# Token stage of a language-model tower: tables centred once, two norms joined, squares on ScalarE, row pairs unrolled in a pipeline

## What was changed

The compound table is centred over its 64 columns before it is split, so that z comes out with zero mean and norm 1 needs no sum and no centring. Norms 2 and 3 become one scaling: the norm of a norm has mean zero and the variance v/(v+eps), so that the factor is (v(1+eps) + eps^2)^-0.5. Squares and the multiplications by the inverse roots go to ScalarE (the latter as eight activations of 128 x 64 each, with a scale per partition). All loops are unrolled, the pairs run as a pipeline with buffers of their own (two of each, three of z, four of the token numbers), VectorE, ScalarE and GpSimd working on different pairs in one turn, and the tile of result numbers is loaded to 4 rows of partitions instead of 64, the rest being set to zero once. The other stages are as before. The core of the diff:

```diff
-        set_up = sem("set_up")
-        wsum_ready = sem("wsum_ready")
-        scale_ready = sem("scale_ready")
-        weff_ready = sem("weff_ready")
-        tables_ready = sem("tables_ready")
-        table_split = sem("table_split")
...
-               ("id_transition", 3, 0, 64), ("id_result", 3, 64, 64)]
+               ("id_transition", 3, 0, 64), ("id_result", 3, 64, 4)]
...
+            for i in range(-2, PAIRS + 1):
+                if i + 2 + IDS_RING < PAIRS:
+                    sp.wait_ge(hot_ready, i + 3)
+                    load_ids(i + 2 + IDS_RING)
+                if i >= 1:
+                    keep_h(i - 1)
...
+            def root_z(p):
+                k = p % 2
+                pool.wait_ge(total_z_ready, p + 1)
+                if p >= 2:
+                    pool.wait_ge(zn_ready, p - 1)
+                nc.gpsimd.tensor_scalar(rstd_z[k][:], total_z[k][:], 1.0 / D, EPS, ALU.mult, ALU.add).then_inc(root_z_step, 1)
+                pool.wait_ge(root_z_step, p + 1)
...
+            def root_h(p):
+                k = p % 2
+                pool.wait_ge(total_h_ready, p + 1)
+                if p >= 2:
+                    pool.wait_ge(xs_ready, p - 1)
+                nc.gpsimd.tensor_scalar(rstd_h[k][:], total_h[k][:], (1.0 + EPS) / D, EPS * EPS, ALU.mult, ALU.add).then_inc(root_h_step, 1)
+                pool.wait_ge(root_h_step, p + 1)
+                nc.gpsimd.tensor_tensor(rstd_h[k][:], rstd_h[k][:], half[:], ALU.pow).then_inc(rstd_h_ready, 1)
+            def finish(p):
+                x = pair_of(X, p)
+                pool.wait_ge(xs_ready, p + 1)
+                nc.gpsimd.tensor_tensor(x, xs[p % 2][:], vec(2), ALU.mult).then_inc(x_scaled, 1)
+                pool.wait_ge(x_scaled, p + 1)
+                nc.gpsimd.tensor_tensor(x, x, vec(3), ALU.add).then_inc(x_done, 1)
+            for i in range(PAIRS + 2):
+                if i >= 2:
+                    root_h(i - 2)
+                if i < PAIRS:
+                    root_z(i)
+                if i >= 2:
+                    finish(i - 2)
+        @block.scalar
+        def _(act):
+            def square_z(p):
+                act.wait_ge(z_ready, p + 1)
+                if p >= 2:
+                    act.wait_ge(total_z_ready, p - 1)
+                nc.scalar.activation(sq_z[p % 2][:], z[p % Z_RING][:], ACT.Square).then_inc(sq_z_ready, 1)
+            def normalise_z(p):
+                k = p % 2
+                act.wait_ge(rstd_z_ready, p + 1)
+                if p >= 2:
+                    act.wait_ge(h_ready, p - 1)
+                for m in range(NT):
+                    last = nc.scalar.activation(zn[k][:, m, :], z[p % Z_RING][:, m, :], ACT.Identity, scale=rstd_z[k][:, m:m + 1])
+                last.then_inc(zn_ready, 1)
+            def square_h(p):
+                act.wait_ge(cen_ready, p + 1)
+                if p >= 2:
+                    act.wait_ge(total_h_ready, p - 1)
+                nc.scalar.activation(sq_h[p % 2][:], cen[p % 2][:], ACT.Square).then_inc(sq_h_ready, 1)
+            def normalise_h(p):
+                k = p % 2
+                act.wait_ge(rstd_h_ready, p + 1)
+                if p >= 2:
+                    act.wait_ge(x_scaled, p - 1)
+                for m in range(NT):
+                    last = nc.scalar.activation(xs[k][:, m, :], cen[k][:, m, :], ACT.Identity, scale=rstd_h[k][:, m:m + 1])
+                last.then_inc(xs_ready, 1)
+            square_z(0)
+            for i in range(PAIRS + 2):
+                if 1 <= i <= PAIRS:
+                    normalise_z(i - 1)
+                if i >= 2:
+                    normalise_h(i - 2)
+                if 1 <= i <= PAIRS:
+                    square_h(i - 1)
+                if i + 1 < PAIRS:
+                    square_z(i + 1)
...
+            def one_hot(p, tiles):
+                if tiles[0] == 0:
+                    dve.wait_ge(ids_loaded[p % IDS_RING], (p // IDS_RING + 1) * (16 * len(IDS)))
+                    if p >= 2:
+                        dve.wait_ge(z_ready, p - 1)
                 for tile in tiles:
-                    last = nc.vector.tensor_scalar(hot[k][:, tile, :], ids[k][:, tile, :], vocab[:, tile:tile + 1],
+                    last = nc.vector.tensor_scalar(hot[p % 2][:, tile, :], ids[p % IDS_RING][:, tile, :], vocab[:, tile:tile + 1],
                                                    None, ALU.is_equal)
                 if tiles[-1] == NK - 1:
                     last.then_inc(hot_ready, 1)
...
+            dve.wait_ge(tables_ready, 1)
+            st = Steps(dve, table_split, 0)
+            st.then(nc.vector.reduce_sum(tab_sum[:], tab_ps[:], axis=AX))
+            st.then(nc.vector.scalar_tensor_tensor(centred[:], tab_sum[:].unsqueeze(2).to_broadcast([P, NK, D]), -1.0 / D, tab_ps[:],
+                                                   ALU.mult, ALU.add))
+            st.then(nc.vector.tensor_copy(table[:, :, 0, :], centred[:]))
+            st.then(nc.vector.tensor_tensor(rest[:], centred[:], table[:, :, 0, :], ALU.subtract))
+            st.then(nc.vector.tensor_copy(table[:, :, 1, :], rest[:]))
+            st.then(nc.vector.tensor_tensor(table[:, :, 2, :], rest[:], table[:, :, 1, :], ALU.subtract))
...
+            def sum_z(p):
+                dve.wait_ge(sq_z_ready, p + 1)
+                if p >= 2:
+                    dve.wait_ge(root_z_step, p - 1)
+                nc.vector.reduce_sum(total_z[p % 2][:], sq_z[p % 2][:], axis=AX).then_inc(total_z_ready, 1)
+            def affine_h(p):
+                k = p % 2
+                st = Steps(dve, h_step, p * H_STEPS)
+                dve.wait_ge(zn_ready, p + 1)
+                if p >= 2:
+                    dve.wait_ge(h_kept[k], (p // 2) * 16)
+                st.then(nc.vector.tensor_tensor(h[k][:], zn[k][:], vec(0), ALU.mult))
+                st.then(nc.vector.tensor_tensor(h[k][:], h[k][:], vec(1), ALU.add))
+                dve.sem_inc(h_ready, 1)
+                st.then(nc.vector.reduce_sum(mean[:], h[k][:], axis=AX))
+                if p >= 2:
+                    dve.wait_ge(xs_ready, p - 1)
+                nc.vector.scalar_tensor_tensor(cen[k][:], mean[:].unsqueeze(2).to_broadcast(SHAPE), -1.0 / D, h[k][:],
+                                               ALU.mult, ALU.add).then_inc(cen_ready, 1)
+            def sum_h(p):
+                dve.wait_ge(sq_h_ready, p + 1)
+                if p >= 2:
+                    dve.wait_ge(root_h_step, p - 1)
+                nc.vector.reduce_sum(total_h[p % 2][:], sq_h[p % 2][:], axis=AX).then_inc(total_h_ready, 1)
+            for i in range(PAIRS + 1):
+                if i < PAIRS:
+                    sum_z(i)
+                if i + 2 < PAIRS:
+                    one_hot(i + 2, range(NK // 2))
+                if i >= 1:
+                    affine_h(i - 1)
+                if i + 2 < PAIRS:
+                    one_hot(i + 2, range(NK // 2, NK))
+                if i >= 1:
+                    sum_h(i - 1)
...
+            for p in range(PAIRS):
                 pe.wait_ge(hot_ready, p + 1)
-                if not (isinstance(p, int) and p < 2):
-
-                    pe.wait_ge(rstd_ready, p * 3 - 5)
...
```

More of the change, by code:

```diff
@@ L84, in _ @@
                 pool.sem_clear(range(min(numbers), max(numbers) + 1))
[L87 to L94, removed]
 def token_stage(net, X):
@@ L103, in token_stage @@
     NK = 4
+    IDS_RING = 4
+    Z_RING = 3
     KW = t["tok_W"].shape[0]
     SHAPE = [P, NT, D]
-    LN_STEPS = 3
+    H_STEPS = 3
     with ExitStack() as ctx:
@@ L122, in token_stage @@
         weff = sb("weff", [KW + 1, NK, D])
+        tab_sum = sb("tab_sum", [P, NK])
+        centred = sb("centred", [P, NK, D])
         table = sb("table", [P, NK, 3, D], BF16)
@@ L127, in token_stage @@
         half = sb("half", [P, NT])
-        ids = [sb(f"ids{k}", [P, NK, N], I32) for k in range(2)]
+        ids = [sb(f"ids{k}", [P, NK, N], I32) for k in range(IDS_RING)]
         hot = [sb(f"hot{k}", [P, NK, N], BF16) for k in range(2)]
[L130 to L133, removed]
+        sq_z = [sb(f"sq_z{k}", SHAPE) for k in range(2)]
+        total_z, rstd_z = [sb(f"total_z{k}", [P, NT]) for k in range(2)], [sb(f"rstd_z{k}", [P, NT]) for k in range(2)]
@@ L134, in token_stage @@
+        zn = [sb(f"zn{k}", SHAPE) for k in range(2)]
         h = [sb(f"h{k}", SHAPE) for k in range(2)]
-        z = [ctx.enter_context(nc.psum_tensor(f"z{k}", SHAPE, F32)) for k in range(2)]
+        mean = sb("mean", [P, NT])
+        cen = [sb(f"cen{k}", SHAPE) for k in range(2)]
+        sq_h = [sb(f"sq_h{k}", SHAPE) for k in range(2)]
+        total_h, rstd_h = [sb(f"total_h{k}", [P, NT]) for k in range(2)], [sb(f"rstd_h{k}", [P, NT]) for k in range(2)]
+        xs = [sb(f"xs{k}", SHAPE) for k in range(2)]
@@ L136, in token_stage @@
+        z = [ctx.enter_context(nc.psum_tensor(f"z{k}", SHAPE, F32)) for k in range(Z_RING)]
         tab_ps = ctx.enter_context(nc.psum_tensor("tab_ps", [P, NK, D], F32))
```

(94 more changed lines are left out.)

## The computation

```python
combined = jnp.concatenate([E_et[event_type], E_fc[fault_class], E_sc[syscall_class],
                            E_of[opcode_family], E_tt[transition_type], E_rc[result_class]], axis=-1)
z = ternary_linear(combined, W, b)      # 96 -> 64, W rounded to -1, 0, 1 times a scale
h = layer_norm(z, gamma, beta)          # norm 1; h is kept for the residual (kept_h)
x = _layernorm(h)                       # norm 2, no gain
x = layer_norm(x, pre_g, pre_b)         # norm 3; x is where the Mamba layers start (H)
# each norm: (x - mean) * rsqrt(var + 1e-5), then its gain and offset
```

## Where the time went without the edit

| what | before |
|---|---|
| median of three runs | 6528.67 us |
| the profiled execution | 6514.65 us, span 6512.9 us |
| busy over the span: PE, DVE, ACT, POOL | 4949.8, 4943.9, 3519.8, 4109.9 us |
| one row pair in the token stage: from its second half of one-hots to that of the next pair (152.16 to 175.29 us) | 23.1 us |
| busy in 100 to 150 us: PE, DVE, ACT, POOL | 8.71, 33.22, 0.00, 18.75 us |
| DMA in 10 to 20 us, and in 100 to 150 us | 307 and 95 GB/s |

### Profiler output for the unedited kernel

One profiled execution on the slowest core, in us unless ns is written; L12 is line 12 of the kernel. 1 busy time (PEld: TensorE's weight loads), 2 busy tenths in 40 slices (PEclk: granted clock), 3 DMA queues, 4 the chain that ended last, 5 costly groups with the idle time before them and its releaser, 6 DMA issues. The chain is left out here.

```text
span 6512.9 us, 75748 instructions
## 1 busy us (share of the span) xinstructions
PE 4949.8 (76%) x18060; PEld 2292.7 (35%) x18060; DVE 4943.9 (76%) x6626; ACT 3519.8 (54%) x5142; POOL 4109.9 (63%) x2227
## 2 busy tenths in 40 slices
PE   2238787787787767787877877715999888879998
PEld 2213333333333323333333333302444355534443
DVE  6659999999999969999999999964444344456555
ACT  0036666666666646666666666612444444434444
POOL 3449999999999969999999999962000000012222
PEclk6569999999999979999999999967999877789999
DMA  4312222222222212222222222200000000000000
GB/s 127 102 43 91 91 85 94 91 91 85 94 88 91 94 57 95 91 89 84 94 91 91 82 94 91 95 30 13 0 0 0 1 0 0 0 13 6 6 6 7
DMA packets 122913, 391.54 MB, mean 60 GB/s; under 512 B 34168, under 2 KB 35385, under 8 KB 114518
## 3 DMA queue, kind: packets, MB, share of 16 engines
q1 hardware_dynamic: 122710, 389.64, 17.3%
HBM read 378.58 MB, written 11.01 MB: 60 GB/s over the span
## 5 line engine op out<-in xcount | busy, mean ns | idle before, releaser
L542 POOL TENSOR_TENSOR m_dBu<-m_dtu,m_Bs 128x1024 f32<-128x1024 f32 x1024 | 2471.2, 2437 | 114.3 <-DMA m_Bs<-m_b_rows 79.6
L796 DVE TENSOR_TENSOR_SCAN m_hs<-m_dA,m_dBu 128x512 f32<-128x512 f32 x2048 | 2387.4, 1206 | 146.4 <-ACT m_dA L681 123.9
L681 ACT ACTIVATE m_dA<-m_dt,m_decay 128x512 f32<-128x512 f32 x2048 | 1376.2, 687 | 587.5 <-DVE m_hs L796 579.9
L929 PE MATMUL m_Y<-m_hC,ident 128*128 128x512 f32 x3072 | 1586.6, 642 | 46.2 <-DVE m_yg L813 46.2
L805 DVE TENSOR_TENSOR m_hC<-m_hs,m_Cb 128x1024 f32<-128x1024 f32 x768 | 916.3, 1193 | 8.9 <-PE m_Cb L915 8.9
L1342 ACT ACTIVATE f_hid<-f_h_ps 128x1024 f32<-128x1024 f32 x512 | 525.1, 1026 | 693.1 <-PE f_h_ps L1615 683.2
L915 PE MATMUL m_Cb<-m_parts,m_pick 96*128 96x512 bf16 x768 | 306.5, 399 | 734.5 <-DVE m_hC L805 733.1
L929 PEld LDWEIGHTS m_Y<-m_hC,ident 128*128 128x128 f32 x3072 | 615.2, 202 | 510.4 <-issue 426.4
L1615 PE MATMUL f_h_ps<-f_xc,f_w1s 64*128 64x512 f32 x2048 | 654.6, 674 | 0.1
L1486 DVE TENSOR_TENSOR f_xc<-f_xT,f_c_ps 128x512 f32<-128x512 f32 x384 | 263.5, 686 | 497.7 <-PE f_c_ps L1606 485.3
L553 POOL TENSOR_TENSOR m_hC_pool<-m_hs,m_Cs 128x1024 f32<-128x1024 f32 x256 | 603.0, 2355 | 38.8 <-PE m_Y L936 36.4
(11 more groups left out here) (237 smaller groups left out, 7403.5 us busy)
## 6 DMA issues: line engine op xcount, KB each, us to landing
m_Bs<-m_b_rows SPq DMA_DIRECT2D x512, 512.0 KB, 3.6
m_Cs<-m_c_rows SPq DMA_DIRECT2D x64, 1024.0 KB, 4.5
ids<-in_id_syscall SPq DMA_DIRECT2D x16, 512.0 KB, 6.0
ids<-in_id_opcode SPq DMA_DIRECT2D x16, 512.0 KB, 6.9
ids<-in_id_event SPq DMA_DIRECT2D x16, 256.0 KB, 3.8
ids<-in_id_fault SPq DMA_DIRECT2D x16, 256.0 KB, 4.2
ids<-in_id_transition SPq DMA_DIRECT2D x16, 256.0 KB, 7.7
ids<-in_id_result SPq DMA_DIRECT2D x16, 256.0 KB, 8.7
```

Of the source, the lines that this page charges most:

```text
L542: nc.gpsimd.tensor_tensor(dBu[n % RING][:], dtu[:], Bs[g % 2][:, n % LOAD, :].unsqueeze(1).to_broadcast([P, NC, S]), ALU.mult).then_inc(db ...
L681: nc.scalar.activation(dA[:, i % SLOTS, :], dt[k][:, c, :], ACT.Exp, scale=decay[:, c, n:n + 1]).then_inc(da_ready, 1)
L796: nc.vector.tensor_tensor_scan(hs[n % RING][:, c, :], dA[:, i % SLOTS, :], dBu[n % RING][:, c, :], 0.0, ALU.mult, ALU.add).then_inc(scan_d ...
L929: last = nc.tensor.matmul(Y[:, c, :], net.ident[:], hC[place[n] % 2][:, c, :], start=(n == BY_VECTOR[0]), stop=False)
```

## Timing with the edit

New time over old: 0.9637, so faster.

The changed kernel took 6289.44 us (6276.84 to 6296.17) against 6529.08 us of the kernel before: a ratio of 0.9637, 95% interval 0.961 to 0.9664, 239.6 us less. The forecast was 6323 us, 6285 to 6370.

The account below looks back on a forecast made before the run. The token stage was taken to be bound by GpSimd's loop, about 7.8 us, plus about 2 us: turn 9.5 us. Sixteen turns 152, start 25, drain 13 make 190 against 396 us, 205 less: 6323 us, range 6285 to 6370.

Parts of the forecast that it names:

- The stage gets 205 us shorter: Token stage: sixteen turns, start and drain take 190 us against 396 before, 205 us less.
- GpSimd's loop of 7.8 us: Token stage, per pair: root of h 2.2, other root or ScalarE's scaling up to 3.1, last gain and offset 2.5 us.
- 2 us of collisions: Token stage, per pair: three VectorE passes with two SBUF operands slowed beside GpSimd passes, making the turn 9.5 us.
- ScalarE's part: Token stage, per pair: sixteen small activations at no more than 0.39 and two squares at about 0.7 us, under 7.6 us.
- Some 25 us until the first z: Start of the token stage: some 25 us pass before the first z, added to the sixteen turns.
- The loads need under 7 us a pair and stay hidden: Token stage loads: 2 MB a pair at 307 GB/s need under 7 us, hidden behind the turn.
- Sixteen turns and 13 us of drain: Token stage: sixteen turns of 9.5 us make 152 us, followed by about 13 us of drain.
- Later stages keep their instructions, so the whole saving is that of the stage: After the token stage: instructions unchanged and the barrier prevents overlap, so the whole 205 us saving shows.
- The strongest way to the other side: Token stage: unrolled program, 192 TensorE instructions a pair, fetched too slowly, some 13 us wait a pair, 6530 us; slower 0.01.

## Looking back

### Why the prediction was right in the whole and wrong in several terms

The main cause of the 239.6 us is the token stage, which ends 199.0 us earlier (the Mamba layers begin at 211.4 instead of 410.4 us): a pair of rows takes 8.8 us instead of 23.1. Sixteen pairs at 14.3 us less would be 229 us; a start that is 11 us later and waits of 17 us for stores took most of the difference to 199 back. The overlap of pairs and the rest of the change share the gain about equally. With all the arithmetic of the change, but one pair after the other, a pair took 16.1 us and the stage ended 102 us earlier than in the kernel before; the overlap gave the other 97 us. How the 102 us divide among the cut passes, the work moved to ScalarE, the written-out loops and the added buffers is not shown. About 26 us more came from the Mamba layers, by an accident of code placement that the forecast did not have.

**The stage gets 205 us shorter.** Right: 199.0 us. But the terms behind it were off both ways, and they cancelled, which is luck: the start was 13 us longer than forecast and 17 us of waits for stores were not in it, while the turns were 11 us shorter in all and the end some 12 us.

**GpSimd's loop of 7.8 us is the tightest, and 2 us of collisions make the turn 9.5 us.** Wrong engine, nearly right size. The turn is 8.8 us, VectorE fills it without a pause, and GpSimd waits 1.2 us in it. ScalarE's part, put at up to 7.6 us (its terms add up to 7.64), took 5.0 us. The collision is real, but it strikes mostly elsewhere: not the passes with two operands, which lost 3.1 us over the whole stage (723, 757 and 789 ns instead of 692), but two of the one-hots of a turn, which take 3.5 us beside GpSimd's gain and offset and 1.4 us otherwise, 18.4 us over the stage. With these two passes left out, one-hots fell from 1034 to 747 ns on average and an undisturbed turn from 8.8 to 7.0 us. The Trainium skill has this in "SBUF — State Buffer", section "Who interferes with whom": VectorE's tensor_scalar, the operation of the one-hots, can enter a mode that uses both of its pairs of ports, one of which it shares with GpSimd, and whoever issues first holds the shared pair for its whole instruction. The trace agrees: the two one-hots started 0.01 us after GpSimd's first pass, and ended 0.5 us after its second. No run shows which mode the one-hots ran in.

**Some 25 us until the first z.** Too short: VectorE's first sum of z came at 37.9 us (26.6 before). The nine small loads that the start waits for were split, and five of them queue behind the token numbers of two pairs, so that VectorE's first instruction starts at 23.7 instead of 8.4 us.

**The loads need under 7 us a pair and stay hidden.** Wrong by 14 us. In the first 80 us 221 GB/s were moved, with the DMA engines 96% busy, and not the 307 of the forecast; the 1.85 MB of a pair's loads make 8.4 us at that rate, as an estimate, close under the turn of 8.8. They were in time all the same, as they run up to four pairs ahead. But the store of the first pair's h, issued behind the loads of later pairs, landed 22.9 us after its issue and held VectorE for 14.0 us, since h has two buffers. With four buffers of h this wait vanished and the stage ended 14.4 us earlier.

**Sixteen turns and 13 us of drain.** The turn came out 0.7 us shorter than forecast, 11 us over 16 turns. From the first sum of z at 37.9 us to the end of the stage at 196.7, sixteen turns of 8.8 us and 16.6 us of waits leave only 1 us for the drain, since the first and last turns hold less work (3.3 us from the first sum of z to the second, 5.4 from the last but one to the last).

**Later stages keep their instructions, so the whole saving is that of the stage.** This is the step that failed: it left out some 26 of the 34 us by which the forecast lay above the result; the 15 us named at the end of this section, less the 6 us that the stage fell short, are the rest. The instructions were the same, but not their place. In the kernel before, some five instruction packets were fetched on one queue in every turn of the Mamba loops (152 over the layers, 23 after the change), and in many turns one of the two rows took longer than its neighbour, by up to 4.8 us. Idle waits that only moved VectorE's program by 477 instructions took the kernel before from 174 to 48 such packets. Its total bears this out: the waits put the Mamba layers 38.5 us later, the whole became only 17.8 us longer (6539.23 against 6521.45 us), so about 21 us came back (8 to 31 by the 95% interval of the total). In the traces with the fetching the Mamba layers took 3711.7 and 3728.2 us, in the six without it 3682.4 to 3702.4, on average 26 us less. TensorE's granted clock is not the reason: where it was 0.94 over these layers, they took 3711.7 us with the fetching and 3682.4 to 3696.1 without, where it was 0.93, 3728.2 us with it and 3698.9 and 3702.4 without. The Trainium skill, "Runtime: NRT & Kernel Launch", section "Instruction fetch mechanics", says that a taken branch whose target is outside the window of pages held forces a fetch before the engine can go on; the packets that went away with VectorE's shift, and its idle time with no visible cause (6.8 us) with them, agree. Why this loop is held at one place and not at the other no run here shows, as it is of the same length.

**The strongest way to the other side: the written-out program is fetched too slowly, with some 13 us of waiting a pair.** It did not happen: TensorE waited for nothing visible for 5.0 us in the whole stage, and writing out its loop alone changed the kernel before by a ratio of 1.0002.

199 and 26 make 225 us. The remaining 15 of the 239.6 us between the medians are not attributed; single runs of the kernel before lie from 6501 to 6551 us, and its profiled run lay 14 us under its median.

### What to carry to other kernels

Where every engine is half idle in a stage, count first what one unit of work costs on each engine, then ask for an order in which no engine waits for another within a unit: here the same arithmetic took 16.1 us a unit in the plain order and 8.8 in the staggered one. In the staggered order one engine was full, and what touched it counted at full price: collisions with a neighbouring engine (1.8 us a turn), a store issued behind prefetched loads (14.0 us), small first loads that now arrive late (VectorE started 15 us later). Before crediting a change with time saved in loops that it did not touch, look at the instruction packets of those loops in both traces.

### What the runs showed of the hardware that was not expected

A loop that does not change can cost 26 us in 3700, or not, by where its code lies: 954 idle waits, 477 instructions, in front of it in VectorE's program removed 126 of 174 instruction packets, and with them a wait of VectorE for nothing visible (6.8 us) and one for GpSimd (13.7 us). The queues of instruction packets are two. On one the packets are of about 16 KB (0.62 MB in 38); it got 9 more when TensorE's loop was written out. On the other they are of about 8 KB (1.43 MB in 174); it is the one that changed with VectorE's shift. Loads that run far ahead delayed the stores issued behind them: the store of 256 KB took 2.0 us (median) from issue to landing in the kernel before, and 7.4 us in the changed one, 22.9 at most. Whether the order in the queue or the share of the busy DMA engines did this was not separated.
